# W_in rows of the state-space mixer turned at every fourth unit of the last attention group, on one PSUM bank

## What was changed

In the last group the 16 blocks are turned at units 1, 5, 9, ... 61 instead of 8, 10, 12, ... 38, all into `ps_kv` instead of `ps_kv` and `ps_kt` in turn; block n waits for the low part of block n - 1. Rows 0 and 1 are loaded at the end of group 2, ahead of the last copies of `v`. In the last group one block of rows instead of two follows each key stack: block 2 follows the stack that block 0 and 1 followed, and so on; blocks 10 to 15 come after the last stack. The operations and the bytes are the same.

```diff
--- before.py
+++ after.py
@@ -605,7 +605,7 @@
 
         def turned_at(t, lag):
 
-            n, odd = divmod(t - lag - 8, 2)
+            n, odd = divmod(t - lag - 1, 4)
             return n if not odd and 0 <= n < TURNED else None
 
         def norm_at(t, lag):
@@ -642,13 +642,12 @@
                 part = slice(c * tiles, (c + 1) * tiles)
                 sp.dma_start(v[:, part, :], vnew[:, part, :]).then_inc(v_in[c], 16)
 
-            def load_rows(k):
-
-                if k == 0:
+            def load_row(n):
+
+                if n == 0:
                     sp.wait_ge(s["kv_ps"], NG * HV)
-                for n in (2 * k, 2 * k + 1):
-                    wait(sp, "wT_ps", n - 1)
-                    sp.dma_start(w_row[:, n % 2, :], mixer_rows(io, n)).then_inc(w_row_in[n % 2], 16)
+                wait(sp, "wT_ps", n - 1)
+                sp.dma_start(w_row[:, n % 2, :], mixer_rows(io, n)).then_inc(w_row_in[n % 2], 16)
 
             def group(g, more):
                 es = g * G * UN
@@ -657,7 +656,7 @@
                         sp.wait_ge(s["es_ready"], es + (h - 2) * UN + 4 * (c + 1))
                         stack(sp, h, c)
                         if not more:
-                            load_rows((h - 2) * NC4 + c)
+                            load_row((h - 2) * NC4 + c + 2)
                     if more:
                         load_head_queries(sp, keep, q_scr, g + 1, h - 2)
                 if more:
@@ -674,6 +673,9 @@
                         stack_low(sp, 0, c)
                     sp.wait_ge(s["es_ready"], es + 3 * UN)
                     load_head_queries(sp, keep, q_scr, g + 1, 2)
+                    if g + 2 == NG:
+                        load_row(0)
+                        load_row(1)
                     for c in range(NC4):
                         sp.wait_ge(s["pv_ready"], es + 3 * UN + 4 * (c + 1))
                         copy_v(c)
@@ -709,6 +711,8 @@
             sp.dma_start(wo, io["L0_xattn_Wo"].rearrange("(c p) n -> p c n", p=P)).then_inc(keep.wo_in, 16)
             sp.dma_start(x, io["x"].rearrange("o (t p) d -> p (o t) d", p=P)).then_inc(keep.xb_in, 16)
             group(NG - 1, False)
+            for n in range(10, TURNED):
+                load_row(n)
 
         @block.gpsimd
         def _(pool):
@@ -788,7 +792,7 @@
             def turned_high(n):
 
                 act.wait_ge(s["wT_ps"], n + 1)
-                act.activation(turned_weights(keep, n)[0], ring[n % 2][:].rearrange("p (c m) -> p c m", c=MC), ACT.Copy).then_inc(s["wh_ready"], 1)
+                act.activation(turned_weights(keep, n)[0], ps_kv[:].rearrange("p (c m) -> p c m", c=MC), ACT.Copy).then_inc(s["wh_ready"], 1)
 
             def group(g, more):
                 for h in range(G):
@@ -872,7 +876,7 @@
 
                 dve.wait_ge(s["wh_ready"], n + 1)
                 hi, lo = turned_weights(keep, n)
-                dve.tensor_tensor(lo, ring[n % 2][:].rearrange("p (c m) -> p c m", c=MC), two_part(hi), ALU.subtract).then_inc(s["wl_ready"], 1)
+                dve.tensor_tensor(lo, ps_kv[:].rearrange("p (c m) -> p c m", c=MC), two_part(hi), ALU.subtract).then_inc(s["wl_ready"], 1)
 
             def row_max(n, u):
                 kb, t = divmod(u, QT)
@@ -991,13 +995,13 @@
             def turn_rows(n):
 
                 pe.wait_ge(w_row_in[n % 2], 16 * (n // 2 + 1))
-                if n < 2:
+                if n == 0:
                     pe.wait_ge(s["v_evac"], NG * HV)
                     pe.wait_ge(s["kthi_ready"], NG * NB)
                 else:
-                    pe.wait_ge(s["wl_ready"], n - 1)
+                    pe.wait_ge(s["wl_ready"], n)
                 for c in range(MC):
-                    last = pe.transpose(ring[n % 2][:, c * P:(c + 1) * P], w_row[:, n % 2, c * P:(c + 1) * P], keep.ident[:])
+                    last = pe.transpose(ps_kv[:, c * P:(c + 1) * P], w_row[:, n % 2, c * P:(c + 1) * P], keep.ident[:])
                 last.then_inc(s["wT_ps"], 1)
 
             def max_unit(g, h, n, u):
```

## The program it belongs to

```python
x = x + _L0_xattn_ref(_layernorm(x, axis=-1), ctx_1024, ...)   # 16 heads of softmax(q k^T) v over 4096 keys, then @ Wo
x = x + _L0_attn_ref(_layernorm(x, axis=-1), L0_attn_W_in, ...)
#   in it: zxbcdt = jnp.einsum('bld,ed->ble', u, W_in)   - needs W_in with its 512 inputs on the partitions
x = x + _L0_ffn_ref(_layernorm(x, axis=-1), ...)
```

## Where the time went without the edit

| what | value |
|---|---|
| time, median of 3 | 859.36 us (858.1 to 861.05) |
| profiled execution | 864.42 us, span 862.7 us |
| granted TensorE clock over the span | 0.895 |
| TensorE matmuls busy | 705.7 us (82%) |
| VectorE busy | 521.4 us (60%) |
| ScalarE busy | 373.5 us (43%) |
| GpSimd busy | 293.5 us (34%) |
| row blocks of `W_in` (`x<-L_attn_W_in`) | 16 DMAs of 256 KB, 3.0 us from issue to landing (median) |

### Profiler output for the unedited kernel

One profiled execution on the slowest core, in us unless ns is written; L12 is line 12 of the kernel. 1 busy time (PEld: TensorE's weight loads), 2 busy tenths in 40 slices (PEclk: granted clock), 3 DMA queues, 4 the chain that ended last, 5 costly groups with the idle time before them and its releaser, 6 DMA issues. The chain is left out here.

```text
span 862.7 us, 13619 instructions
## 1 busy us (share of the span) xinstructions
PE 705.7 (82%) x5139; PEld 531.9 (62%) x5139; DVE 521.4 (60%) x922; ACT 373.5 (43%) x693; POOL 293.5 (34%) x240
## 2 busy tenths in 40 slices
PE   2856958999798996989978599859769677999997
PEld 2445836776466764667744366429735457899996
DVE  3773575676557775577755467034873344777674
ACT  1340443466454665546655356403333143434441
POOL 2010752768456685467854235500300100000000
PEclk9955966999799998999999789978988777999999
DMA  9712025222272212722218552014020202333410
GB/s 308 251 37 84 20 53 142 60 62 49 71 202 60 60 38 63 221 60 51 48 31 248 169 145 66 2 35 106 4 100 2 80 29 81 121 101 103 167 34 25
DMA packets 48207, 77.49 MB, mean 90 GB/s; under 512 B 15934, under 2 KB 28238, under 8 KB 47918
## 3 DMA queue, kind: packets, MB, share of 16 engines
q1 hardware_dynamic: 46238, 73.88, 30.3%
q10 hardware_dynamic: 1904, 2.74, 1.0%
HBM read 39.80 MB, written 5.24 MB: 52 GB/s over the span
## 5 line engine op out<-in xcount | busy, mean ns | idle before, releaser
L745 POOL TENSOR_TENSOR probs_pair_sum<-probs 128x512 f32<-128x512 f32 x128 | 166.7, 1320 | 187.7 <-PE ps_o L1052 171.0
L880 DVE TENSOR_REDUCE row_max<-ps_m 128x1 f32<-128x512 f32 (+1 forms) x256 | 169.5, 683 | 89.1 <-PE ps_m L1013 87.6
L801 ACT ACTIVATE probs<-ps_e 128x512 f32<-128x512 f32 x256 | 149.2, 599 | 148.5 <-PE ps_e L1029 146.3
L1013 PE MATMUL ps_m<-k_stack,q_group 96*128 96x512 f32 (+1 forms) x256 | 116.6, 468 | 15.2 <-DVE row_max L880 10.4
L1029 PE MATMUL ps_e<-q_group,k_stack 99*128 99x256 f32 x512 | 114.3, 308 | 14.8 <-DVE q_group L894 11.1
L1029 PEld LDWEIGHTS ps_e<-q_group,k_stack 99*128 99x128 f32 x512 | 92.4, 198 | 44.0 <-issue 13.5
L725 POOL TENSOR_TENSOR k_rstd<-k_var,minus_half 128x16 f32<-128x16 f32 x32 | 94.4, 2950 | 2.6 <-POOL k_var L722 0.2
L1042 PE MATMUL ps_o<-probs,v 128*32 128x256 f32 x1024 | 81.6, 411 | 0.0
L1013 PEld LDWEIGHTS ps_m<-k_stack,q_group 96*128 96x128 f32 x256 | 50.5, 202 | 47.7 <-DVE row_max L880 21.8
L1052 PE MATMUL ps_o<-probs_pair_sum,ones_hd 128*32 128x256 f32 x512 | 52.6, 399 | 3.1 <-POOL probs_pair_sum L745 3.1
L1042 PEld LDWEIGHTS ps_o<-probs,v 128*32 128x32 f32 x1024 | 31.8, 116 | 26.4 <-issue 8.2
(11 more groups left out here) (374 smaller groups left out, 1389.8 us busy)
## 6 DMA issues: line engine op xcount, KB each, us to landing
k_stack<-k_T_hi SPq DMA_DIRECT2D x128, 128.0 KB, 2.5
k_stack<-k_T_lo SPq DMA_DIRECT2D x64, 128.0 KB, 2.9
v<-v_new SPq DMA_DIRECT2D x12, 512.0 KB, 3.3
down_rows<-L_ffn_down_proj_w SPq DMA_DIRECT2D x8, 704.0 KB, 7.3
ctx_in<-ctx SPq DMA_DIRECT2D x8, 512.0 KB, 12.2
x<-L_attn_W_in SPq DMA_DIRECT2D x16, 256.0 KB, 3.0
gate_rows<-L_ffn_gate_proj_w SPq DMA_DIRECT2D x8, 512.0 KB, 4.0
up_rows<-L_ffn_up_proj_w SPq DMA_DIRECT2D x8, 512.0 KB, 5.2
```

The source lines that it names most:

```text
L745: pool.tensor_tensor(prs[:, pair % 2, :], probs(n * UN + 2 * j), probs(n * UN + 2 * j + 1), ALU.add).then_inc(s["pair_ready"], 1)
L801: act.activation(probs(i), ps_e[u % 2][:], ACT.Exp).then_inc(s["p_ready"], 1)
L880: dve.reduce_max(mx[:, t, kb:kb + 1], ps_m[u % 2][:, 0:keys_in(kb)], AX.X).then_inc(s["mx_ready"], 1)
L1013: pe.matmul(ps_m[u % 2][:, 0:m], qg[0:3 * HD, h, t * P:(t + 1) * P], kst[h % 2][0:3 * HD, kb * BK:kb * BK + m], start=True, stop=True).the ...
```

## Measured

Change in run time: +0.68%.

The changed kernel takes 865.33 us (median of 8, 862.22 to 871.73) against 859.51 us for the kernel before (8 executions, same chip): a ratio of 1.0068, 95% interval 1.0035 to 1.0101. It is slower by 5.8 us, beyond the upper end of the stated range (860.5 us). On a second chip the same two kernels gave 866.93 and 861.25 us, 1.0054 (1.0027 to 1.0081).

What follows compares the result with a forecast made beforehand. TensorE was taken to bound the last attention group. 1.5 us won in the wait plus 1.2 us from turns half hidden in the last head made 2.7 us less: 856.7 us, between 852.5 and 860.5 us.

Steps and rivals of the forecast that it cites:

- The remaining turns cost the same, as their number does not change: Last group, turns outside the stall and last head: no change in cost; one bank is enough at a spacing of four units.
- Four turns in the last head take 2.4 us, and half hides: Last head, where TensorE idles 1.38 and 2.12 us in 10: four turns of 0.6 us, half hidden, 1.2 us gained.
- The change does not remove the wait; block 2 lands at about the same time, up to 1.7 us later: TensorE's 8.9 us DMA wait at unit 8 remains; block 2, needed at unit 9, lands about 481 us or up to 1.7 later.
- 1.5 us is won, as two turns and a bit of work fall into the wait: At the stall: two turns (1.2 us) plus a maximum and a score (about 1.2 us), less up to 1.7 us delay.
- The way to a slower time that the prediction named: Early rows delay v copies, 2 MB and block 2 over 1.7 us; last-head transposes hold up scores: 862.5 us; slower chance 0.10.

## Looking back

### Why the prediction was wrong

The forecast was 856.7 us, 2.7 us faster. Measured was 5.8 us slower, 865.33 against 859.51 us. The main cause is the place of the turns in the cycle of four units (a unit is two tiles of 128 keys of one head; TensorE does the weighted values and sums of four units in one batch, at unit 4n + 1): with only the turns, and the copies that follow them, moved from units 4n + 1 to 4n, and everything else of the change kept, the kernel took 859.31 us (0.9984 of the kernel before, 0.9955 to 1.0013). What the early loads could have given, 9 us by the run that made them alone, is lost to a second cause: block 2 is needed at unit 9, and its rows land no sooner.

**"The remaining turns cost the same, as their number does not change": this step failed.** A turn has no price of its own. In units 22 to 57 the kernel before makes nine turns in 40.52 us, the changed one makes eight in 44.37 us, in both traces of each within 0.02 us. Where the number of turns is the same, four in units 32 to 48, the kernel before takes 19.97 us, the changed one 21.54 us, and the one with its turns at 4n 20.42 us. TensorE has light units, where it waits for the row maxima or for exp, and one heavy unit in four, 4n + 1, with the batch of weighted values and sums. The kernel before turns only at even units, 4n and 4n + 2. At 4n the transposes fill a wait, as the kernel with its turns there shows: 3.73 us for a cycle with a turn in the last head, against 3.55 without one and 4.49 with one at 4n + 1. Units 4n + 2 were not tried by themselves. At 4n + 1 nothing waits once the scores are out, and the transposes push the batch back. That their number is the same says nothing of the sum; the prediction read the mean idle share of 10 us stretches instead of where in the cycle the idle time lies.

**"Four turns in the last head take 2.4 us, and half hides": this step failed too, in the same direction.** None of it hid in the cycles that can be read at the full clock, and each turn cost more than its 0.6 us on TensorE: the cycle from unit 50 to 54 went from 3.55 to 4.49 us, 0.94 us a turn. Half is the transposes. The other half is not TensorE's work at all: ScalarE's copy of the high part, 0.59 us, was programmed one unit after the turn, ahead of three exps that the scores wait for. With only the copies of ScalarE and VectorE moved a unit earlier, ScalarE's under the batch, the cycle was 3.99 us and the kernel took 862.21 us (1.0015 of the kernel before, 0.9985 to 1.0045). The Trainium skill, page "TensorE: Matmul & The Clock Gate", section "Architectural detail: the array is 16× 32×32, not 1× 128×128", calls ScalarE's queue a strict FIFO; the trace agrees, as the exp that follows the copy starts at 542.40 us, 0.47 us behind it, though its scores had been made before. The prediction counted one engine, and the turn has a part on each of three.

**"The change does not remove the wait; block 2 lands at about the same time, up to 1.7 us later": this held, but for the size of the delay.** Block 2 waited 8.48 us, until 483.40 us, where the first block of the kernel before waited 8.91 us, until 481.13 us. From the start of the group the landing is at 20.17 and 20.47 us in the two traces of the changed kernel against 18.21 and 18.84 us in those of the kernel before, 1.3 to 2.3 us later.

**"1.5 us is won, as two turns and a bit of work fall into the wait": the size was wrong.** The scores of unit 10 start 24.9 us after the start of the group in the changed kernel (25.7 in its second trace), 23.3 us in the kernel before (24.8): nothing is won. The two turns at units 1 and 5 lie ahead of the wait, in heavy units, and make the first eight units 1.5 us longer (10.39 against 8.89 us). The early loads do pay if what follows them is needed later: alone, on the old schedule with block 2 at unit 12, they cut the wait to 4.25 us and the kernel to 851.30 us (0.9868 of the kernel before, 0.9811 to 0.9925); and the changed kernel with its turns at 4n and block 2 at unit 12 waits 3.57 us and takes 849.12 us (0.9863, 0.9799 to 0.9927), about 10 us less than with block 2 at unit 8, by medians on two chips.

**The way to a slower time that the prediction named** (early rows delay the copies of v and the 2 MB by more than 1.7 us; transposes hold up the scores; 862.5 us) had the right second half, at too low a price and for the last head alone. Its first half does happen: in the first traces the 2 MB are issued 8.7 us after the start of the group instead of 5.7, and the rows behind them land 1.3 to 2.3 us later. But it is not what makes the kernel slower: the early loads alone make it faster, and with them and the turns at 4n it takes the time of the kernel before.

**What stays open.** From unit 22 to unit 63 the changed kernel loses 5.3 to 7.1 us (54.70 and 56.18 us against 49.43 and 49.13), near the 5.8 us measured. But in units 0 to 22 its traces are faster, 40.4 and 41.2 us against 43.8 and 45.5, so that whole profiled executions differ by 2.0 us in the first pair. The gain lies behind the stall: from unit 12 to unit 22 the kernel before takes 19.0 and 19.3 us, the changed one 14.2 in both traces. The traces of the kernel before have a stretch there, 495 to 502 us, at a granted clock of 0.55 and 0.64, that the changed kernel lacks, and just ahead of it TensorE waits 1.8 us for the negated row maxima of VectorE, a wait that the changed kernel lacks too. Both profiled executions of the kernel before were well above its medians (864.42 and 866.90 us against 859.5 and 860.3), those of the changed kernel by less (866.41 and 868.75 against 865.3 and 866.9). So the executions that were only timed probably do not have this stretch in full. Their mean granted clock agrees: 0.899 at the median of 23 executions of the kernel before, 0.896 in the profiled one and 0.894 to 0.897 in the four slowest, where 6.8 us at half the clock, as the first trace has there, would account for 0.004. It stays an inference, as no trace shows them. Nor is it known how much of the loss behind unit 57, where the changed kernel takes 10.33 and 11.81 us to unit 63 against 8.91 and 8.63, is turns and how much is the lower clock that falls into it. How much of the gain of the two faster kernels is the shorter wait (5 us for the early loads alone, 7 us for the later block 2) and how much is clock and a freer VectorE after it was not separated either.

### What to carry to other kernels

Price a piece of background work by the slot it goes into, not by its duration: find, in the timeline of one cycle, the wait that it would fill, and check the slot of its part on every engine that it visits (here 0.94 us a turn at 4n + 1, 0.2 us at 4n). Work spread evenly at a stride equal to the period of the main loop hits the same slot every time, so a wrong offset is paid in full and a right one costs little. And a load issued earlier gains only what the next load behind the same traffic does not ask back: on the old schedule two early blocks gave 9 us, with the third needed at unit 12; with the turns at 4n and the third needed at unit 8 they gave nothing that could be measured (0.9984 of the kernel before, 0.9955 to 1.0013).

### What the runs showed that was not expected

The length of a stretch is repeatable to a few hundredths of a microsecond across executions and chips where the granted clock is the same (44.37 and 44.37 us, 40.52 and 40.50 us over 35 units), while whole executions of one kernel spread over 9 us. Such stretches from traces settled what intervals of whole times left touching. One bank at a spacing of four units cost next to nothing: nine turns in 41.00 us against 40.52 us with two banks at a spacing of two. And removing about 5 us of waiting early in the group gave 9 us in the time. Part of it may be VectorE, which falls behind after the stall: in the kernel before, TensorE waits for it at unit 14 (the first row, L889) and for 1.3 us at unit 16 (the longest of the second row), where with the early loads alone the first wait is gone and none of the second kind is over 0.3 us. The rows are of the kernel before, 440 to 567 us:

```profile
PE ps_m L1019 <- DVE minus_max_parts L889: 1.8, 1, 1.8
PE ps_e L1029 <- DVE q_group L894: 2.2, 4, 1.3
```

The granted clock after the wait may be another part: the early loads alone run the stretch 495 to 502 us at 1.00 and TensorE busy all of it, where the kernel before has 0.55:

```profile
495.00:502.00 7.00, 7.00 (x77) 4.72 (x75) 5.62 (x10) 5.03 (x10) 2.53 (x2) 1.00 0.67 200
```

The Trainium skill, page "TensorE: Matmul & The Clock Gate", section "Part 1: The HAM clock gate (the "warmup" mystery)", names two levels of that clock, 1.2 and 2.4 GHz. The transposes of the changed kernel agree with it: 0.60 us for four at 464.25 us, where the granted clock is 1.00, and 1.12 us for the four right after the stall, at 483.40 us, where it is 0.50.
